# Banded attention in 32-query blocks: the layers stage of an eight-core megakernel rewritten

**Profile.** How to read it: one execution, slowest core, us unless ns; L and a number is a source line. 1 busy time by engine, 2 the same in 40 slices (tenths; PEclk the granted TensorE clock), 3 DMA queues, 4 the chain that set the end, 5 groups by cost and what they waited for, 6 DMA issues and landing times. The chain is left out here.

```text
span 889.5 us, 13822 instructions; the slowest of 8 cores (866.9 to 889.5 us)
## 1 busy us (share of the span) xinstructions
PE 733.8 (82%) x4635; PEld 459.6 (52%) x4644; DVE 589.7 (66%) x1552; ACT 527.2 (59%) x1420; POOL 392.6 (44%) x339
## 2 busy tenths in 40 slices
PE   5388987999998965788978897888888888888885
PEld 1144453455556623455655565556555655465564
DVE  5854436765443545688787878787878787878752
ACT  2321233767881223577876787678767876787670
POOL 2252012221102046677558655765576557655601
PEclk9689899999999986798997899789978997899795
DMA  8031001510100043000020003000300000000000
GB/s 244 0 110 66 0 1 47 180 45 19 34 1 1 1 138 122 0 2 1 1 98 34 1 1 126 7 1 1 131 1 1 1 1 1 1 1 1 1 1 10
DMA packets 5494, 31.94 MB, mean 36 GB/s; under 512 B 1264, under 2 KB 2288, under 8 KB 4272
## 3 DMA queue, kind: packets, MB, share of 16 engines
q1 hardware_dynamic: 5424, 31.05, 10.6%
HBM read 27.31 MB, written 0.20 MB: 31 GB/s over the span
## 5 line engine op out<-in xcount | busy, mean ns | idle before, releaser
L1709 POOL TENSOR_TENSOR lay_turned<-lay_raw,lay_table 128x512 f32<-128x512 f32 x72 | 109.9, 1548 | 125.9 <-ACT lay_raw L1865 125.9
L1754 PE MATMUL banks<-lay_weights,lay_xT 128*128 128x512 f32 x216 | 135.6, 750 | 11.1 <-ACT lay_raw L1865 10.4
L1887 ACT ACTIVATE lay_prob<-lay_minus_scores,lay_minus_max 128x160 f32<-128x160 f32 x288 | 119.3, 419 | 6.5 <-DVE lay_minus_max L2001 6.3
L2039 POOL TENSOR_TENSOR lay_rnorm<-lay_norm,constants_sb 128x16 f32<-128x16 f32 x36 | 107.0, 2971 | 3.0
L2001 DVE CUSTOM_DVE_ANT_0 lay_minus_scores<-banks,late_sb,lay_minus_scale 128x160 f32<-128x160 f32 x288 | 92.8, 376 | 4.7 <-PE banks L1801 4.7
L2013 DVE TENSOR_TENSOR lay_prob<-lay_prob,lay_rsum 128x640 f32<-128x640 f32 x72 | 81.0, 1125 | 2.5
L99 POOL TENSOR_SCALAR norm_veps<-norm_moments 128x2 f32<-128x2 f32 x20 | 4.5, 225 | 149.0 <-DVE norm_moments L528 124.8
L1754 PEld LDWEIGHTS banks<-lay_weights,lay_xT 128*128 128x128 f32 x216 | 45.5, 239 | 46.4 <-issue 23.6
L1763 PE MATMUL banks<-constants_sb,lay_qk 128*128 128x128 f32 x288 | 50.1, 315 | 17.4 <-POOL lay_qk L1716 15.4
L1831 PE MATMUL banks<-lay_probT,lay_v 128*64 128x128 f32 x576 | 64.0, 319 | 0.2 <-issue 0.2
L1801 PE MATMUL banks<-lay_kT,lay_qT 64*128 64x160 f32 x576 | 60.6, 330 | 2.1 <-DVE lay_kT L1652 1.6
(11 more groups left out here) (331 smaller groups left out, 1653.0 us busy)
## 6 DMA issues: line engine op xcount, KB each, us to landing
lay_weights<-layers SPq DMA_DIRECT2D x6, 2820.0 KB, 11.1
weights_later_sb<-weights_later SPq DMA_DIRECT2D x1, 3787.5 KB, 14.4
att_qk<-att_rotated SPq DMA_DIRECT2D x54, 64.0 KB, 2.0
weights_sb<-weights SPq DMA_DIRECT2D x1, 2636.5 KB, 15.6
early_sb<-early SPq DMA_DIRECT2D x1, 1592.0 KB, 19.4
late_sb<-late SPq DMA_DIRECT2D x1, 672.0 KB, 5.6
weights_sb<-weights SPq DMA_DIRECT2D x1, 617.0 KB, 7.7
x_all<-L_attn_x SPq DMA_DIRECT2D x1, 256.0 KB, 3.7
```

The lines of the kernel that those rows point to most:

```text
L1709: e.tensor_tensor(part[:, :, to], src[:, :, of], sin, ALU.mult).then_inc(s[f"turned_ready_{what}"], 1)
L1754: mm = e.matmul(out[:], lb.xT[:, at(n) * P:(at(n) + 1) * P], W(n, "qkv")[:, 512 * c:512 * (c + 1)], start=True, stop=True)
L1887: i = e.activation(lb.prob[:, u % 2, 2 * j + odd], lb.scores[:, u % 2, 2 * j + odd], ACT.Exp, bias=lb.nmx[:, k, odd, j:j + 1], scale=-1.0, ...
L2039: e.tensor_tensor(lb.rn[:, k, h], lb.norm2[:, k, h], half.to_broadcast([P, H7]), ALU.pow).then_inc(s[f"rnorm_ready_{what}"], 1)
```

**Starting point.**

| what | value |
|---|---|
| time, median of 2 runs | 891.37 us (890.99 to 891.75) |
| span of the profiled execution (core 6, the slowest) | 889.5 us |
| spans of the eight cores | 866.9 to 889.5 us |
| TensorE busy, share of the span | 733.8 us, 82% |
| VectorE busy | 589.7 us, 66% |
| ScalarE busy | 527.2 us, 59% |
| GpSimd busy | 392.6 us, 44% |
| first and last start of the copy that begins one of the 18 tiles | 323.0 and 814.8 us |
| so one tile takes, (814.8 - 323.0) / 17 | 28.9 us |

**Computes.**

```python
DIM = 128; DEPTH = 6; HEADS = 16; DIM_HEAD = 64; WINDOW = 32; QK_SCALE = 8.0
def l2norm(t):
    return t / jnp.maximum(jnp.linalg.norm(t, axis=-1, keepdims=True), 1e-12)
...
# each layer: shift half of the columns by one token, project to q, k, v,
# l2norm(q) * q_scale, l2norm(k) * k_scale, rotary tables (q times scale, k over scale),
# sim = 8 * q.k over the 32 keys before the query and the query itself, softmax,
# out = attn.v, project with Wo, residual; then shift, layernorm, GELU-gated MLP, residual
```

**Modification.** The scores of a tile are computed in blocks of 32 queries by 64 keys (SPAN = 64, four blocks in a tile), for eight heads at once (UNIT = 8, two units in a tile). The mask is written into the bank by a bf16 product with the identity and the scores are added to it. The softmax is four VectorE instructions and one exponential for eight heads. The probabilities of two heads, 128 x 128, are turned by one transpose. The values are laid by 16 DMA transfers per tile (14 in the last of a layer) from the tile where token is the partition into blocks where the 64 keys of a block are the partitions of one half. The queries are now scaled on VectorE as the keys are. Six PSUM banks go round and two are shared by scores and attention values. The rotary table is formed for each tile, the normalization uses another instruction, VectorE gives its copies to ScalarE, weights are loaded from ScalarE's queue, and all four lists are new.

```diff
-SPAN = WIN + P
+SPAN = 2 * WIN
+BLOCKS7 = P // WIN
...
-GROUP = 4
-NG = H7 // GROUP
+UNIT = 8
+NU = H7 // UNIT
...
+    "tensor": (
+        "rq1:0 S1:-1 mlpT:-2 T0:-1 gate:-2 V0:-1 v0:0 T1:-1 v1:0 value:-2 V1:-1 mlp:-2 out:-1 x:1 kT0:0 shift:-1 rk1:1 qT0:0 "
+        "rk0:1 S0:0 kT1:0 qT1:0 rq0:1"
+    ),
+    "scalar": (
+        "gate:-2 O0:-1 C1:-1 v1:0 v0:0 O1:-1 x:1 kT0:0 qT0:0 rk1:1 rk0:1 square_k:1 kT1:0 qT1:0 E0:0 rq0:1 rq1:1 square_q:1 "
+        "mlpT:-1 C0:0 E1:0"
+    ),
+    "vector": (
+        "D0:-1 M1:-1 squares_q:0 D1:-1 straight_k:0 straight_q:0 value:-2 add_k:0 mlp:-2 scale_k:0 out:-1 scale_q:0 shift:-1 "
+        "moments:-1 normalize:-1 M0:0 squares_k:1"
+    ),
+    "gpsimd": (
+        "norms_k:0 turned_q:0 norms_q:0 add_q:0 bias:-1 rstd:-1 table:1 turned_k:1"
+    ),
...
         @block.sync
...
+                for r in range(2):
+                    wait_read(e, ("v", r, n))
+                    v = lb.v[:, n % 2, 512 * r:512 * (r + 1)]
+                    own, before = slice(DK7 * r + WIN, DK7 * r + SPAN), slice(DK7 * r, DK7 * r + WIN)
+                    for b in range(BLOCKS7):
+                        src = v[WIN * b:WIN * (b + 1)]
+                        e.dma_start(lb.blocks[own, a, b].rearrange("p h d -> p (h d)"), src).then_inc(s[f"laid{a}"], 16)
+                        if b < BLOCKS7 - 1:
+                            e.dma_start(lb.blocks[before, a, b + 1].rearrange("p h d -> p (h d)"), src).then_inc(s[f"laid{a}"], 16)
...
-                for j, odd in ((0, 0), (0, 1), (1, 0), (1, 1)):
-                    r = slice(DK7 * odd, DK7 * (odd + 1))
-                    mm = e.matmul(S(u, odd)[:, j * SPAN:(j + 1) * SPAN], lb.qT[r, 2 * g + j, n % 2],
-                                  lb.kT[r, 2 * g + j, at(n) * P:at(n) * P + SPAN], start=True, stop=True, skip_group_check=True)
...
+                wait_pair(u, "S")
+                wait_read(e, ("kT", i, n))
+                wait_read(e, ("qT", i, n))
+                mask = lb.mask[:, min(at(n), 1)].unsqueeze(1).to_broadcast([P, UNIT // 2, SPAN])
+                for odd in range(2):
+                    e.matmul(pair[:, odd].rearrange("p (j k) -> p j k", k=SPAN), lb.ident[:], mask, start=True, stop=False, skip_group_check=True)
+                for j in range(UNIT // 2):
+                    for b in range(BLOCKS7):
+                        for odd in range(2):
+                            r = slice(DK7 * odd, DK7 * (odd + 1))
+                            keys = at(n) * P + WIN * b
+                            mm = e.matmul(pair[WIN * b:WIN * (b + 1), odd, j * SPAN:(j + 1) * SPAN],
+                                          lb.qT[r, 4 * i + j, n % 2, WIN * b:WIN * (b + 1)], lb.kT[r, 4 * i + j, keys:keys + SPAN],
                                           start=False, stop=True, skip_group_check=True)
...
+            def values(i, n):
...
+                for jj in range(2):
+                    for b in range(BLOCKS7):
+                        for odd in range(2):
+                            for r in range(2):
+                                h = UNIT * i + 4 * jj + 2 * r + odd
+                                rows = slice(DK7 * r, DK7 * (r + 1))
+                                mm = e.matmul(pair[DK7 * odd:DK7 * (odd + 1), r, jj * P + WIN * b:jj * P + WIN * (b + 1)],
+                                              lb.blocks[rows, at(n), b, block_place(h)[1]],
+                                              lb.probT[rows, u % 2, 2 * odd + jj, WIN * b:WIN * (b + 1)],
+                                              start=True, stop=True, skip_group_check=True)
...
             def exponentials(u):
...
-                        i = e.activation(lb.prob[:, u % 2, 2 * j + odd], lb.scores[:, u % 2, 2 * j + odd], ACT.Exp,
-                                         bias=lb.nmx[:, k, odd, j:j + 1], scale=-1.0,
-                                         accum_out=lb.sm[:, k, 2 * j + odd:2 * j + odd + 1])
...
+                e.activation(lb.prob[:, u % 2], lb.scores[:, u % 2], ACT.Exp, scale=QK_SCALE).then_inc(s["prob_ready"], 1)
...
+                e.wait_ge(s["scores_psum"], u + 1)
+                sc = pair.rearrange("p c (j k) -> p c j k", k=SPAN)
+                mx = lb.mx[:, u % 4].rearrange("p (c j) -> p c j", c=2)
+                e.tensor_reduce(mx, sc, AX_X, ALU.max).then_inc(s["max_ready"], 1)
+                e.wait_ge(s["max_ready"], u + 1)
...
+                e.tensor_tensor(by_head(lb.scores[:, u % 2]), sc, mx.unsqueeze(3).to_broadcast([P, 2, UNIT // 2, SPAN]),
+                                ALU.subtract).then_inc(s["less_max"], 1)
...
+                prob = lb.prob[:, u % 2]
+                e.tensor_reduce(lb.sm[:, u % 4], prob, AX_X, ALU.add).then_inc(s["sum_ready"], 1)
+                e.wait_ge(s["sum_ready"], u + 1)
+                e.reciprocal(lb.rs[:, u % 4], lb.sm[:, u % 4]).then_inc(s["rsum_ready"], 1)
                 e.wait_ge(s["rsum_ready"], u + 1)
-                prob = lb.prob[:, u % 2]
-                e.tensor_tensor(prob, prob, lb.rs[:, k].unsqueeze(2).to_broadcast([P, GROUP, SPAN]), ALU.mult).then_inc(s["divided"], 1)
...
+                e.tensor_tensor(prob, prob, lb.rs[:, u % 4].unsqueeze(2).to_broadcast([P, UNIT, SPAN]), ALU.mult).then_inc(s["divided"], 1)
```

More of the change, by code:

```diff
@@ L1488, with block_place @@
 TILES = DEPTH * WT
-UNITS7 = TILES * NG
+UNITS7 = TILES * NU
 WEIGHT_BUFFERS = 3
-QK_BUFFERS = 4
+NORM_BUFFERS = 4
+TABLE_BUFFERS = 6
+SLOTS = 6
+def block_place(h):
+    return (h // 2) % 2, 2 * (h // 4) + h % 2
 class LayerBuffers:
@@ L1580, in work_of @@
 def work_of(engine):
[L1582 to L1593, removed]
@@ L1596, in layers_stage @@
-def layers_stage(nc, ps, x_win, x_in, C, late, half, lb, layers_dram, nb, out):
-    names = ("zeroed slot_full slot0_read slot1_read slot2_read first_half_turned sq_ready_k sq_ready_q squares_ready_k squares_ready_q "
+    for n in range(-2, TILES + 4):
+        for item in ORDER[engine].split():
+            what, d = item.split(":")
+            if 0 <= n + int(d) < TILES:
+                half = what[-1] if what[-1] in "01" else ""
+                yield what.removesuffix(half), int(half or 0), n + int(d)
@@ L1613, in layers_stage @@
     at = lambda n: n % WT
-    has_before = lambda u: at(u // NG) >= 1
-    befores = lambda u: sum(has_before(w) for w in range(u))
     W = lambda n, name: lb.w(layer_of(n), name)
+    pair = banks[:, SLOTS:SLOTS + 2, 0:UNIT * SPAN // 2]
+    laid_by = (16, 16, 14)
     with stage(nc, "lay", names) as (block, s):
-        S = lambda u, odd: ps[2 + 2 * (u % 2) + odd]
         def bank(slot):
-            return ps[(0, 1, 7)[SLOT[slot] % 3]]
+            return ps[SLOT[slot] % SLOTS]
         def read_signal(slot):
-            return s[f"slot{SLOT[slot] % 3}_read"]
+            return s[f"slot{SLOT[slot] % SLOTS}_read"]
         waited = {}
@@ L1691, in wait_weights @@
                 loads = layer // WEIGHT_BUFFERS + (layer % WEIGHT_BUFFERS > 0)
-                e.wait_ge(s[f"weights{layer % WEIGHT_BUFFERS}"], 16 * loads)
+                if is_news(e, f"weights{layer % WEIGHT_BUFFERS}", loads):
+                    e.wait_ge(s[f"weights{layer % WEIGHT_BUFFERS}"], 16 * loads)
         def wait_raw(e, what, n):
             for i in range(2):
[L1697 to L1709, removed]
@@ L1763, in fill @@
                         mm = e.transpose(out[:, c * P:(c + 1) * P], src[:, (4 * i + c) * P:(4 * i + c + 1) * P], C["ident"])
+                elif what == "T":
+                    u = NU * n + i
+                    e.wait_ge(s["divided"], u + 1)
+                    for t in range(UNIT // 2):
+                        mm = e.transpose(out[:, t * P:(t + 1) * P], lb.prob[:, u % 2, 2 * t:2 * t + 2].rearrange("p h k -> p (h k)"), C["ident"])
                 elif what == "out":
-                    for g in range(NG):
-                        wait_read(e, ("V", 0, NG * n + g))
+                    e.wait_ge(s["values_read"], NU * (n + 1))
                     for c in range(PAIRS7):
@@ L1839, in _, with scores @@
-            for slot in work_of("tensor"):
-                what, i, n = slot
-                if what in LAG:
-                    {"S": scores, "T": turn_probabilities, "V": values}[what](n)
+            def scores(i, n):
+                u = NU * n + i
+                if u == 0:
+                    e.wait_ge(s["constants_ready"], 2)
+                wait_pair(u, "S")
[11 more added lines that the diff above has]
+                                          lb.qT[r, 4 * i + j, n % 2, WIN * b:WIN * (b + 1)], lb.kT[r, 4 * i + j, keys:keys + SPAN],
+                                          start=False, stop=True, skip_group_check=True)
+                mm.then_inc(s["scores_psum"], 1)
@@ new lines, in values @@
+            def values(i, n):
+                u = NU * n + i
+                wait_pair(u, "V")
+                wait_read(e, ("T", i, n))
+                wait_laid(e, n)
+                if at(n) >= 1:
```

(63 more changed lines are left out.)

362 lines of the change are left out of this document (144 added, 218 removed).

**Effect.** Run time went down by 14.8%.

| | before | after |
|---|---|---|
| time | 891.37 us | 759.26 us (759.04 to 759.48, 2 runs) |
| ratio after / before | | 0.8518, 95% interval 0.8481 to 0.8555 |
| profiled execution: slowest core | 889.5 us | 757.3 us |
| first and last start of the copy that begins a tile | 323.0 and 814.8 us | 322.8 and 695.8 us |
| one tile, on that core | 28.9 us | (695.8 - 322.8) / 17 = 21.9 us |

The kernel is 132 us faster. On the slowest core 7.0 x 17 = 119 us of it lie between the first and the last of these copies, and 13 us behind the last one.

What follows compares the result with a forecast made beforehand. The prediction took TensorE to bound the last stage: 1.4 us more work per tile, idle time down from 4.3 to about 1.6 us, so 1.3 us less per tile, 18 times, 23 us: about 868 us, range 835 to 940.

Steps and rivals of the forecast that it cites:

- the term for the idle time: Last stage, per tile: TensorE's idle time was to fall from 4.3 to about 1.6 us.
- TensorE's own work: Last stage's attention, per tile: 12.4 us against 11.0, so TensorE was to have 1.4 us more to do.
- the cost of a small product: Attention, per tile: 128 score instructions at about 38 ns, 4.9 us; 128 value instructions at 45 ns, 5.8 us.
- The mask: Attention scores on TensorE: adding the mask was to cost 0.5 us per tile.
- TensorE bounds it: Last stage, 18 tiles of 28.9 us: TensorE, busy 302 of 355 us, was taken to set the time.
- The reasons given: Last stage: softmax in few long instructions, copies spread and six banks going round were to cut TensorE's idle time.
- The transfers: Last stage: the DMA transfers of values were to stay hidden.
- The other side: Attention: 256 small products at 60 ns, 15.4 us, tile 3.4 us longer, near 953 us; slower by over 2% had 0.34.

**Why the prediction was wrong.**

The prediction was 868 us, between 835 and 940; the kernel took 759.3 us. The direction was right, but only by the term for the idle time: for TensorE's own work the prediction had the wrong sign. The premise that TensorE sets the time did not hold for the old kernel.

**The main cause.** The change makes the attention's products cheap on TensorE by spreading them over the array: 12.3 ns for each score instruction and 16.6 ns for each value instruction. With the same small products issued so that neighbours fall on the same part of the array, and all else as in the new kernel, they cost 36.6 and 50.3 ns, TensorE was busy 279.2 of 280 us and the time was 879.8 us instead of 759.3. That is 120 of the 132 us. The saving reaches the tile's time only in the new kernel, though. With TensorE's attention work cut by 4.8 us per tile in the old kernel, and all else kept, a tile took 28.0 us instead of 28.0 to 28.9 us. Which part of the rest of the change lets it through, the lists, the banks or the copies, was not separated, apart from two shares given below.

**The step that failed: the cost of a small product.** The prediction took 38 ns for each of the 128 score instructions and 45 ns for each of the 128 value instructions, and so gave TensorE 1.4 us more per tile. They took 12.3 and 16.6 ns, together 3.7 us instead of 10.7, and TensorE was busy 4.6 us less per tile. (The mask, put at 0.5 us without a row, took 0.6 us.) It scaled the rows of large products, in which only two parts of the array were in use, by their columns, and lowered the 60 ns of small products on one row group to 45. It did not count into how many independent parts the new shapes split the array: 64 rows by 32 columns for the scores, 64 by 64 for the values. With most of the overlap taken away the instructions cost 36.6 and 50.3 ns, close to the 38 and 45 ns assumed, and the kernel ended at 879.8 us, close to the 868 us predicted, though TensorE then hardly idled, where the prediction left 1.6 us per tile. The Trainium skill, in "TensorE: Matmul & The Clock Gate", section "Part 3: Packing small matmuls", says that products on different 32x32 parts of the array run at the same time. The traces agree: 12.3 ns against 36.6 ns for the same score instructions in the two orders.

**The premise: "TensorE bounds it".** It was read from the busy share, 302 of 355 us. In the old kernel that share was high and yet not what set the time. Cutting 4.8 us of TensorE's work per tile brought the slowest core from 28.9 to 28.0 us, and gave nothing on the cores that had 28.0 us before: TensorE was busy 204.8 instead of 237.4 of 280 us there and idled the rest. Cutting the softmax on VectorE and ScalarE gave 1.9 us per tile, both together 26.2 us, still 4.3 us above the new kernel and with TensorE idle 61 of 280 us. What does set the time is argued from the timelines and not shown. They look like a loop: the root of the layernorm stood in GpSimd's list behind the turned keys and norms of a later tile, and TensorE waited up to 4.3 us a tile for what followed.

**The idle time: right in size.** From 4.3 to 1.6 us per tile was expected, 2.7 us less. On the slowest cores it went from (492 - 406.4) / 17 = 5.0 to (373 - 328.5) / 17 = 2.6 us, 2.4 us less. The reasons given were partly right. The long instructions of the softmax are worth 2.5 us per tile in the new kernel (24.3 us a tile and 819.1 us in all with them split head by head). Six banks were not tested. The placement of the layernorm's transpose behind 7.6 us of TensorE's work, which the prediction did not name, is worth 1.1 us per tile: with it 2.7 us of work behind instead, a tile took 22.8 us on the cores of the highest clock, against 21.7 us.

**The transfers: right.** The values laid in blocks by DMA stay hidden; no wait of TensorE in the stage is put down to one.

**The other side.** A price of 60 ns for every small product would have given 953 us. It is near what an instruction costs when its neighbour uses the same part of the array: with the overlap undone single starts lay 55 to 60 ns apart within such a run. But runs on different parts overlapped at their ends even there, so the mean was 36.6 and 50.3 ns, and in the new kernel 12.3 and 16.6 ns.

**What stays open.** From the old lists with both cuts (26.2 us a tile) to the new kernel (21.7 to 21.95 us) some 4.3 us are left to the new lists as a whole, with the banks, the query scaling on VectorE and the copies on ScalarE. Moving the layernorm's transpose alone behind two projections in the old lists gave 29.0 to 29.2 us a tile against 28.0 to 28.9: TensorE's wait moved to the probabilities. The place of the root in GpSimd's list was not tried alone, and neither were the banks. Within the overlap, the share of different rows is not separated from that of different banks, which always changed together.

**What to carry to other kernels.**

Price a small product by how many independent parts of the array its neighbours use, not by its columns alone, and issue neighbours on different rows and columns: here the order of nested loops was worth 120 us. Before a busy share is called the bound, take away some of that engine's work and see whether the period follows: here 302 busy of 355 us was not the bound, and 4.8 us less work per tile gave 0 to 0.9 us. When cores are compared by their clock, take the clock of the stage in question: the means over the execution were 0.86 and 0.90 where the stage had 0.89 and 0.90. In fixed lists one item placed behind a later tile's work may hold all engines; a single move in the old lists freed nothing.

**What the runs showed of the hardware.**

- 64 float32 products' instructions (two to a product) of 64 rows, 32 weight columns and 64 moving columns started 12.3 ns apart on average, a product every 24.7 ns, when neighbours alternated over rows and columns, and 36.6 ns apart when four products in a row used the same part. With 64 weight columns and 32 moving ones it was 16.6 ns, against 50.3 ns with eight products in a row on one part. Within such a run the single starts lay 55 to 60 ns apart; at a change of columns within one bank the next start came after 5 to 7 ns. The Trainium skill, in "TensorE: Matmul & The Clock Gate", section "Wait — 56ns, not 53.3ns?", gives a floor of about 25 ns from start to start however small the product is; the average of 12.3 ns per instruction lies below it, and here the measurement decides.
- The same normalization of 128x64 values on VectorE took 273 ns with nothing beside it, 720 ns on average beside a 0.74 us GpSimd product in the kernel after, and 1240 to 1290 ns with each half beside one of two GpSimd products of turned keys (2.46 us together, so 1.23 us each) in the kernel before, in either of two instruction forms. The Trainium skill, in "GPSIMD Engine Reference", section "1. Specifications", says that GpSimd's SBUF interfaces are shared with VectorE. The traces agree in that the length follows the neighbour.
- With the overlap undone, where TensorE was busy nearly all the time, a tile followed TensorE's granted clock from the first to the last tile: 26.7 us at 0.92, 27.4 us at 0.90, 28.0 us at 0.86.
